# Attention and Hadamard feed-forward on eight cores: loads in more pieces, the mask applied by GpSimd to the exponentials, casts, norms and products moved between engines

## The edit

- The causal mask of the transposed scores is no longer added by a matmul. GpSimd limits the exponentials of the diagonal tiles to finite, non-negative values and multiplies them by a table of ones and zeros. The mask of the scores for the row maxima stays.
- The cast of the middle part goes from VectorE to ScalarE. The normalization of x is done by ScalarE for the second to fourth piece; GpSimd computes minus mean times reciprocal deviation for it. The product of the context with the reciprocal denominators goes from VectorE to GpSimd.
- A partition of x holds two adjacent rows of the array, and one of W_Q's load likewise; the copy out of the transposes restores the order. W_up, W_gate, W_down and the residual's x come in two loads each, and the gate and up matmuls wait for the half that they use.
- The planner's constants (windows, loads' order, slack, bank caps) and the warm-up matmuls (34 before, 31 after) are others, so the order of the work is another too.

```diff
-    "project": [(-3567.5, -1502.2), (-182.5, -1463.4), (741.5, -6437.2), (2549.5, 1601.8)],
-    "values": [(723.8, 3380.0), (-2146.6, -1029.8), (1709.7, 1091.4), (-655.5, 1197.0)],
-    "maxima": [(968.7, -3075.2), (45.9, -5299.5), (213.3, -2183.1), (-1342.6, 27.6)],
-    "scores": [(-614.6, -3186.3), (-961.4, -1325.8), (-243.9, 1608.1), (1144.7, -3584.2)],
-    "context": [(-2551.1, -1104.1), (-1085.1, -222.8), (-1689.3, 3690.6), (994.6, -2157.6)],
-    "ffn": [(2567.9, 576.6), (203.1, 2362.6), (1374.4, 405.5), (1255.8, -3186.2)],
+    "project": [(-2716.3, -7090.4), (-4755.5, -5249.6), (-2039.4, -4227.4), (770.5, 2447.9)],
+    "values": [(4114.1, 7404.9), (849.2, 1882.0), (3346.6, -2175.7), (-11329.3, -11286.3)],
+    "maxima": [(-2127.0, -4553.6), (-395.1, -4784.5), (-1874.1, -555.9), (-73.4, 797.2)],
+    "scores": [(-2436.5, -4409.8), (-2119.3, -2154.1), (491.1, 1522.9), (501.7, -1173.9)],
+    "context": [(-3948.9, 2114.9), (-1796.6, 5687.2), (-11156.0, 1610.0), (-664.4, -1717.4)],
+    "ffn": [(3746.0, 7282.6), (1213.6, 3744.3), (545.0, 5518.8), (-2083.0, -11067.4)],
 }
-FOLD_FROM, FOLD_STEP = 947.1, 993.6
-MIX_FROM, MIX_STEP, LATER_FROM, D_FROM = -369.3, -31.4, 15.4, -555.6
-EARLY = [("x load", 0), ("id load",), ("uq load",), ("wdkv load",), ("x load", 2), ("x load", 1), ("x load", 3), ("kv load",), ("h load",), ("uv load",), ("ones load",), ("mask load",)]
-LATER_STEP = 6.4
-IDENT_FROM = -233.6
-STAY = 1355.7
-SLACK = {"PE": 20.0, "ACT": 53.0, "DVE": 52.0, "Pool": 233.0, "SP": 5.025964243e+16, "FFN": 1000000000.0}
+FOLD_FROM, FOLD_STEP = 1815.3, 140.1
+MIX_FROM, MIX_STEP, LATER_FROM, D_FROM = -405.1, -248.2, -212.4, -468.8
+EARLY = [("x load", 0), ("id load",), ("uq load",), ("x load", 1), ("x load", 2), ("wdkv load",), ("mask load",), ("x load", 3), ("uv load",), ("kv load",), ("ones load",), ("h load",)]
+LATER_STEP = 22.1
+IDENT_FROM = 394.2
+STAY = 947.8
+SLACK = {"PE": 23.0, "ACT": 186.0, "DVE": 111.0, "Pool": 272.0, "SP": 1670911.0, "FFN": 1000000000.0}
...
-WARM_UP = {("xt", 0): 14, ("xt", 1): 7, ("xt", 2): 1, ("ckv", 1): 2, ("k", 1, 0): 5, ("v", 1, 0): 5}
+WARM_UP = {("xt", 0): 9, ("xt", 1): 5, ("xt", 2): 2, ("ckv", 0): 2, ("q", 1, 0): 5, ("wq",): 3, ("v", 0, 0): 2, ("v", 1, 0): 1, ("v", 2, 0): 1, ("v", 3, 0): 1}
...
-CAPS = {"sa": 4, "st": 3, "gu": 6, "pv": 4}
+CAPS = {"sa": 4, "st": 4, "gu": 7, "pv": 3}
...
+    if kind == "clip":
+        return [("exp",) + rest + (0,), ("keep",)]
...
-    key_tiles = x_keys.rearrange("(a t p) d -> a p t d", p=P, t=TK)
+    key_tiles = x_keys.rearrange("(a p t) d -> a p t d", p=P, t=TK)
...
-                    sp.dma_start(xr[:], own_rows).then_inc(xr_loaded, 16)
+                    i, = rest_
+                    sp.dma_start(xr[:, 2 * i:2 * i + 2], own_rows[:, 2 * i:2 * i + 2]).then_inc(xr_loaded[i], 16)
...
-                    sp.dma_start(w_q_sb, w_q.rearrange("(t p) c -> p t c", p=P)).then_inc(uq_loaded, 16)
+                    sp.dma_start(w_q_sb.rearrange("p (w t) c -> p w t c", w=2), w_q.rearrange("(w p t) c -> p w t c", w=2, p=P)).then_inc(uq_loaded, 16)
...
-                if kind == "w load":
-                    sp.dma_start(wug[:, :, 0:J], w_up_t.rearrange("(t p) j -> p t j", p=P)).then_inc(w_loaded[0], 16)
-                if kind == "g load":
-                    sp.dma_start(wug[:, :, J:2 * J], w_gate_t.rearrange("(t p) j -> p t j", p=P)).then_inc(w_loaded[1], 16)
+                if kind in ("w load", "g load"):
+
+                    i, (jp,) = ("g load", "w load").index(kind), rest_
+                    cols, columns = slice(J // JPS * jp, J // JPS * (jp + 1)), (w_gate_t, w_up_t)[i].rearrange("(t p) j -> p t j", p=P)
+                    sp.dma_start(wug[:, :, (J, 0)[i]:(J, 0)[i] + J][:, :, cols], columns[:, :, cols]).then_inc(w_loaded[i][jp], 16)
                 if kind == "d load":
-                    sp.dma_start(wd[:], w_down_t.rearrange("(t p) c -> p t c", p=P)).then_inc(d_loaded, 16)
+                    i, = rest_
+                    tiles = slice(JT // 2 * i, JT // 2 * (i + 1))
+                    sp.dma_start(wd[:, tiles], w_down_t.rearrange("(t p) c -> p t c", p=P)[:, tiles]).then_inc(d_loaded, 16)
...
+                if kind == "keep":
+
+                    pool.wait_ge(mask_loaded, 16)
+                    nc.gpsimd.tensor_scalar(keep[:], mask_t, 0.0, None, ALU.is_ge).then_inc(keep_ready, 1)
+                if kind == "clip":
+
+                    qt, quad, kt = rest_
+                    if n == 0:
+                        pool.wait_ge(keep_ready, 1)
+                    wait_taken(pool, "st", qt, quad, *last_scores(qt, kt))
+                    slot, first = probs_slot(qt, quad, kt)[0], first_query(qt, kt)
+                    diagonal = probs[:, slot, :, first:first + G]
+                    nc.gpsimd.tensor_scalar(diagonal, diagonal, FINITE, 0.0, ALU.min, ALU.max).then_inc(clipped, 1)
+                    pool.wait_ge(clipped, 2 * n + 1)
+                    nc.gpsimd.tensor_tensor(diagonal, diagonal, keep[:].unsqueeze(1).broadcast_to((P, QUAD, G)), ALU.mult).then_inc(clipped, 1)
+                if kind == "share":
+
+                    qt, quad = rest_
+                    pool.wait_ge(denominators_ready, n + 1)
+                    blocks = turned[:, qt, quad].rearrange("p (t w) -> p t w", w=32)
+                    both = turned[:, qt, 2 * (quad // 2)].rearrange("p (t i w) -> p t i w", i=2, w=DH)[:, :, quad % 2]
+                    nc.gpsimd.tensor_tensor(both, blocks[:, :, 0:DH], rden[:, qt, quad].unsqueeze(2).broadcast_to((P, WIDTH // 32, DH)),
+                                            ALU.mult).then_inc(ctx_scaled, 1)
...
-                    root("ln1", slice(TK * a, TK * (a + 1)))
+                    tiles = slice(TK * a, TK * (a + 1))
+                    if a:
+                        nc.gpsimd.tensor_scalar(minus_mean1[:, tiles], mv["ln1"][:, tiles, 0], -1.0, None, ALU.mult).then_inc(scaled_mean, 1)
+                    root("ln1", tiles)
+                    if a:
+                        pool.wait_ge(scaled_mean, 2 * rooted_ln1 + 1)
+                        pool.wait_ge(rooted["ln1"], n + 1)
+                        nc.gpsimd.tensor_tensor(minus_mean1[:, tiles], minus_mean1[:, tiles], rstd["ln1"][:, tiles], ALU.mult)\
+                          .then_inc(scaled_mean, 1)
+                        rooted_ln1 += 1
...
-                    nc.scalar.activation(xT[:, :, CK * a:CK * (a + 1)], src[:].rearrange("p (c n) -> p c n", c=DT), ACT.Copy)\
+                    in_order = src[:].rearrange("p (c t n) -> p c n t", c=DT, t=TK)
+                    nc.scalar.activation(xT[:, :, CK * a:CK * (a + 1)].rearrange("p c (n t) -> p c n t", t=TK), in_order, ACT.Copy)\
...
+                if kind == "cast":
+                    wait_taken(act, *rest_)
+                    nc.scalar.activation(part_of(rest_, 1), rest[:, n % 2], ACT.Copy).then_inc(part_ready[1], 1)
+                if kind == "ln1 apply":
+                    a, = rest_
+                    act.wait_ge(scaled_mean, 2 * (n + 1))
+                    for t in range(TK * a, TK * (a + 1)):
+                        nc.scalar.activation(xk[:, t, :], xk[:, t, :], ACT.Identity, bias=minus_mean1[:, t:t + 1],
+                                             scale=rstd["ln1"][:, t:t + 1]).then_inc(xn_ready[a], 1)
...
-                    dve.wait_ge(psum_taken[bank], before + 1)
-                    nc.vector.tensor_copy(part_of(rest_, 1), rest[:, n % 2]).then_inc(part_ready[1], 1)
...
-                    done = step_done(nc.vector.reciprocal(rden[:, qt, quad], blocks[:, :, DH]))
-                    dve.wait_ge(dve_done, done)
-                    both = turned[:, qt, 2 * (quad // 2)].rearrange("p (t i w) -> p t i w", i=2, w=DH)[:, :, quad % 2]
-                    ctx_scaled[rest_] = step_done(nc.vector.tensor_tensor(
-                        both, blocks[:, :, 0:DH], rden[:, qt, quad].unsqueeze(2).broadcast_to((P, WIDTH // 32, DH)), ALU.mult))
+                    nc.vector.reciprocal(rden[:, qt, quad], blocks[:, :, DH]).then_inc(denominators_ready, 1)
...
-                    first, heads, masks = first_query(qt, kt), heads_shared(qt, kt), kt >= DIAGONAL[qt]
+                    first, heads = first_query(qt, kt), heads_shared(qt, kt)
                     width = WIDTH - first
                     for i in range(heads):
                         at = QUAD * quad + h + i
                         last = nc.tensor.matmul(dst[:, width * i:width * (i + 1)], k_stack[0:KM, kt // TK, at, P * (kt % TK):P * (kt % TK + 1)],
-                                                q_stack[0:KM, qt, at, first:WIDTH], start=(i == 0), stop=not masks, skip_group_check=True)
-                    if masks:
-                        diagonal = dst[:, 0:heads * width].rearrange("p (h n) -> p h n", h=heads)[:, :, 0:G]
-                        last = nc.tensor.matmul(diagonal, ident16[:], mask_t.unsqueeze(1).broadcast_to((P, heads, G)),
```

(57 more changed lines are left out.)

46 lines of the change are left out of this document (30 added, 16 removed).

## The computation

```python
def reference(L0_attn_x, ...):
    def _L0_attn_ref(x, W_DQ, W_UQ, W_DKV, W_UK, W_UV, W_O, b_O):
        c_q = jnp.einsum('bnc,qc->bnq', x, W_DQ)
        q = jnp.einsum('bnq,dq->bnd', c_q, W_UQ)
        c_kv = jnp.einsum('bnc,kc->bnk', x, W_DKV)
        k = jnp.einsum('bnk,dk->bnd', c_kv, W_UK)
        v = jnp.einsum('bnk,dk->bnd', c_kv, W_UV)
        # 16 heads of 16; SCALE = 4
        scores = jnp.einsum('bhqd,bhkd->bhqk', q, k) / SCALE
        scores = jnp.where(causal, scores, -jnp.inf)
        attn = jax.nn.softmax(scores, axis=-1)
        ctx = jnp.einsum('bhqk,bhkd->bhqd', attn, v)
        return jnp.einsum('bnd,cd->bnc', ctx, W_O) + b_O

    def _L0_ffn_ref(input, SU_ug, SU_dp, Wscale_ug, Wscale_dp, W_up, W_gate, W_down):
        x = fwht(x * SU_ug) / SCALE
        x_up = x @ W_up.T * (Wscale_ug[:INTER] * SCALE)
        x_gate = x @ W_gate.T * (Wscale_ug[INTER:] * SCALE)
        x = jax.nn.silu(x_gate) * x_up
        x = fwht(x * SU_dp) / SCALE
        return x @ W_down.T * (Wscale_dp * SCALE)

    x = x + _layernorm(_L0_attn_ref(_layernorm(x), ...))
    x = x + _layernorm(_L0_ffn_ref(_layernorm(x), ...))
    return x        # x is (4, 1024, 256) float32, INTER = 1024
```

## The kernel as it stood

| | |
|---|---|
| time, median of 3 runs | 160.9 us (160.54 to 162.65) |
| the profiled execution's own time | 161.62 us |
| its span on the slowest core | 159.8 us (cores: 155.1 to 159.8) |
| TensorE matmul busy | 146.6 us, 92% |
| VectorE busy | 104.6 us, 65% |
| ScalarE busy | 70.0 us, 44% |
| GpSimd busy | 42.4 us, 27% |
| transferred | 12.02 MB |

### One profiled run, no edit

The page is one execution under the profiler, slowest core; times in us unless marked ns, Lnnn a source line. Parts: engine busy times, 40 slices in busy tenths (PEclk is TensorE's granted clock), DMA queues, the critical chain, the costliest instruction groups (busy, mean ns, idle before and its releaser), DMA issues.

```text
span 159.8 us, 4595 instructions; the slowest of 8 cores (155.1 to 159.8 us)
## 1 busy us (share of the span) xinstructions
PE 146.6 (92%) x1862; PEld 116.2 (73%) x1862; DVE 104.6 (65%) x269; ACT 70.0 (44%) x178; POOL 42.4 (27%) x69
## 2 busy tenths in 40 slices
PE   7889999599996959999999999999999999999970
PEld 2365558485735645599788869999989999899950
DVE  2368629899996865798999999465411445743452
ACT  3123541612854744214492617839688424002200
POOL 1209779898318210032400000002100003110011
PEclk9999999999999996899999999999999999999999
DMA  4988754553276996003000000000000000010001
GB/s 94 210 232 270 200 158 122 159 138 101 29 138 155 259 332 127 0 4 98 7 4 0 4 0 4 2 6 2 4 4 0 4 4 0 0 66 4 0 33 35
DMA packets 13018, 12.02 MB, mean 75 GB/s; under 512 B 1694, under 2 KB 12350, under 8 KB 12990
## 3 DMA queue, kind: packets, MB, share of 16 engines
q1 hardware_dynamic: 12996, 11.72, 28.3%
HBM read 6.16 MB, written 0.52 MB: 42 GB/s over the span
## 4 chain that ended last, share of the span: by engine, by line
PE 63%; SPq 19%; DMA 8%; issue 5%; ACT 1%; DVE 1%; POOLq 0%; POOL 0%; DVEq 0%; ACTq 0%
PE psum_X L1390 19%; SPq L832 15%; PE psum_X L1350 10%; PE psum_X L1331 10%; PE psum_X L1305 7%; PE psum_X L1402 7%; DMA probs<-w_q 4%; PE psum_X L1375 2%; DMA q_stack<-max_parts 2%; PE psum_X L1360 2%; PE psum_X L1335 2%; DMA few_rows<-b_o 2%; SPq L839 1%; PE psum_X L1216 1%; PE psum_X L1312 1%
## 5 line engine op out<-in xcount | busy, mean ns | idle before, releaser
L1080 DVE TENSOR_REDUCE row_max<-psum_X 128x1 f32<-128x512 f32 (+3 forms) x76 | 44.5, 651 | 2.6 <-PE psum_X L1305 1.6
L991 ACT ACTIVATE probs<-psum_X 128x512 f32<-128x512 f32 x80 | 37.7, 573 | 15.8 <-PE psum_X L1331 15.0
L1390 PE MATMUL psum_X<-hx,wug 128*128 128x128 f32 x256 | 32.5, 278 | 0.0
L1390 PEld LDWEIGHTS psum_X<-hx,wug 128*128 128x128 f32 x256 | 30.3, 192 | 1.2 <-issue 0.9
L1331 PE MATMUL psum_X<-q_stack,k_stack 99*128 99x128 bf16 (+1 forms) x320 | 23.1, 214 | 0.9 <-DMA q_stack<-max_parts 0.6
L1331 PEld LDWEIGHTS psum_X<-q_stack,k_stack 99*128 99x128 bf16 x320 | 19.8, 98 | 4.1 <-issue 2.1
L1305 PE MATMUL psum_X<-k_stack,q_stack 96*64 96x512 bf16 (+1 forms) x160 | 21.1, 357 | 1.2 <-DMA q_stack<-q_parts 1.1
L1350 PE MATMUL psum_X<-probs,v_ones 128*32 128x128 f32 (+1 forms) x640 | 18.8, 266 | 1.8 <-issue 1.8
L1350 PEld LDWEIGHTS psum_X<-probs,v_ones 128*32 128x32 f32 x640 | 16.4, 111 | 4.3 <-issue 3.1
L1018 ACT ACTIVATE tanh_g<-psum_X,ffn_constants 128x128 f32<-128x128 f32 x32 | 9.1, 369 | 20.8 <-PE psum_X L1390 20.8
L857 POOL TENSOR_TENSOR rstd_lna<-var_eps_lna,minus_half 128x1 f32<-128x1 f32 x4 | 2.2, 558 | 52.9 <-DVE var_eps_lna L1042 52.9
(11 more groups left out here) (95 smaller groups left out, 185.7 us busy)
## 6 DMA issues: line engine op xcount, KB each, us to landing
k_stack<-k_parts SPq DMA_DIRECT2D x24, 128.0 KB, 2.4
q_stack<-q_parts SPq DMA_DIRECT2D x24, 64.0 KB, 2.7
xk<-x_keys SPq DMA_DIRECT2D x4, 256.0 KB, 6.7
wd<-w_down_t SPq DMA_DIRECT2D x1, 1024.0 KB, 6.0
wug<-w_up_t SPq DMA_DIRECT2D x1, 1024.0 KB, 9.5
wug<-w_gate_t SPq DMA_DIRECT2D x1, 1024.0 KB, 12.2
probs<-w_q SPq DMA_DIRECT2D x1, 512.0 KB, 6.7
xr<-x_own SPq DMA_DIRECT2D x1, 512.0 KB, 5.9
```

Source lines behind the costliest of these rows:

```text
L991: nc.scalar.activation(probs[:, slot, h:h + heads, first:WIDTH], scores, ACT.Exp, scale=DH ** -0.5)\
L1080: nc.vector.tensor_reduce(of[:, columns], src[:, 0:pairs * keys].rearrange("p (i n) -> p i n", i=pairs), AX_X, ALU.max).then_inc(psum_take ...
L1390: last = nc.tensor.matmul(psum[bank][:, WIDTH * jj:WIDTH * (jj + 1)], wug[:, c, j0:j0 + P], hx[:, qt, c], start=(c == 0), stop=(c == DT - 1))
```

## Timing with the edit

Change in run time: -2.8%.

The changed kernel takes 0.9716 times the time of the kernel before, 95% interval 0.9665 to 0.9766: 2.8% faster. With the 161.1 us of the runs of before beside it, that is 156.5 us. The plain median of its four runs is 158.2 us, because two of them were disturbed on one die; the ratio leaves those out. The profiled execution took 157.2 us.

What follows compares the result with a forecast made beforehand. Until about 50 us the chain of waits runs mostly through W_Q's load and SyncE; from 60 us TensorE is busy without a gap. 160.9 - 3.0 + 0.5 - 0.5 - 0.8 + 0.6 - 1.2 = 156.5 us, range 153.3 to 160.3.

Steps and rivals of the forecast that it cites:

- The mask matmuls: On TensorE, 32 matmuls adding the causal mask to the transposed scores go; 2% of the chain, about 3.2 us, 3.0 taken off.
- later context products: Context products start about 1.5 us later after each diagonal exponential, mostly covered by other streams' matmuls; 0.5 us added.
- a removed matmul is worth its issue time: From 60 us TensorE is busy without a gap, so each matmul removed there saves its issue time.
- GpSimd has room: GpSimd, nearly idle from 60 us on, can take 32 pairs of operations of 1.3 to 1.5 us, some 45 us.
- VectorE's relief: VectorE loses some 7 us of products, casts and normalizations; TensorE doesn't wait at 80 to 90 us, so only about 0.5 us gained.
- Longer pieces and more loads: Longer contiguous pieces of x and W_Q save 0.8 us; five more loads cost SyncE issue time, plus 0.6 us.
- The stall from 56 to 60 us: TensorE idles 1.8 us while weights load, then its clock falls to 0.67; other placing of loads may save 1.2 us.

## Looking back

### Why the prediction was right in its sum and wrong in its steps

The prediction was 156.5 us, within 153.3 to 160.3, and the ratio gives 156.5 us. The steps behind that agree with the runs less well, and that the sum came out to the tenth is luck: the term for VectorE was far too small, and terms for loads and a stall, whose named causes the runs don't bear out, filled its place.

- **The mask matmuls, 3.0 us less 0.5 us for later context products.** The size was right for the changed kernel: with the 32 matmuls added to it again, beside GpSimd's operations, it took 0.9891 of the time before instead of 0.9716, 2.8 us more (1.1 to 4.5 by the intervals). The step that a removed matmul is worth its issue time failed for the kernel before: with only those matmuls left out it took 0.9975 of its time, with an interval that spans no change and ends at a gain of 1.2 us. Half of the 32 run ahead of the gate and up matmuls, where TensorE waited for others; the first gate or up matmul started at 68.4 us with and without the mask. The cores of that run also lost more clock, a mean of 0.989 against 0.993. What the later context products cost was not measured.
- **GpSimd has room.** The prediction looked from 60 us on. It is right behind 65 us, where GpSimd was busy 33 to 36 of the 85 us up to 150, and not ahead of it. Its 32 pairs took 36.2 us where 45 were estimated, and it was busy 83.6 us instead of 42.4; but from 30 to 65 us it was busy 31.0 of 35 us in the mean over the cores, against 16.8 before. It has 1% of the chain of waits on the slowest core and 14%, 8% and 7% on three others, on the first of these most of it the mixing of W_down. No run took the pairs off GpSimd, so their price is open.
- **VectorE's relief, 0.5 us.** This is the step that failed most. The prediction looked at 80 to 90 us, where VectorE is 96% busy before and after and TensorE never waits, and took the rest to be like it. With the 12 casts and 16 products back on VectorE, in the changed order, the kernel took 0.9890 of the time before, 2.8 us more than the changed one (1.8 to 3.9 by the intervals): the term was sized at a fifth. VectorE then held 21% of the chain of waits on the slowest core instead of 4%, and from 60 to 70 us TensorE was busy 8.5 us instead of 10.0 on a core at full clock in that stretch. The work moved was under-sized too: 7 us were estimated, and VectorE's busy time fell by 9.5 us, from 104.6 to 95.1.
- **Longer pieces and more loads, 0.8 us less and 0.6 us more.** With the loads whole and the old layouts the changed kernel took 0.9722 of the time before against 0.9716. That fits a sum of 0.2 us, but the two terms were not told apart. x landed in a median of 6.65 us over the cores with either layout, W_Q in 6.15 and 6.0 us, so the landing that the 0.8 us were taken for isn't seen. The prediction priced the load of W_Q by its 4% of the chain of waits; with the loads whole it had 5% of the slowest core's chain in the changed order, and the time was the same.
- **The stall from 56 to 60 us, 1.2 us.** The stall went on the slowest core: TensorE is busy 4.00 of those 4 us, against 2.21. In the mean over the cores it is busy 3.7 us, against 2.9, so some of it stays. The cause named, other placing of the loads, isn't borne out for the loads' pieces, since with whole loads TensorE was busy 4.00 us there on every core. Their place in the order can't be told from the rest of the order. The low clock behind the stall, 0.67, stood on that one core: another was idle as long and kept 1.00.

The main cause of the measured 2.8% is that two engines were relieved together, in an order chosen for it. TensorE loses 32 matmuls and VectorE some 9 us of casts and products; giving back either one alone costs 2.8 us of the 4.6 us (161.1 x 0.0284). The chains of waits from 30 to 65 us show why one relief isn't enough. With the mask matmuls back and VectorE still relieved, TensorE has over 80% of that chain on seven of eight cores. With the casts and products back and the matmuls still gone, VectorE's row maxima alone have 28% to 33% on all eight, and VectorE is busy 33.3 of the 35 us instead of 30.9. And in the kernel before, with the matmuls left out and VectorE loaded as it was, the gain was 0.4 us. The two prices add up to 5.6 us, more than the gain, but their intervals are too wide to show that they overlap. Nor is it shown whether VectorE's relief or the new order is what lets the matmuls count: what the order is worth with neither relief was not measured. The order doesn't carry over by itself: the kernel before with the planner's constants of the changed one took 181.9 us, and the changed kernel with the constants of before 185.5 us.

VectorE's casts and products have a second price, which the prediction left out. With the 12 casts and 16 products back on VectorE and GpSimd busy about twice as long as before, VectorE's product of two SBUF tensors rose on one core from a mean of 233 to 332 ns (225 to 234 and 297 to 332 ns over all cores) and its cast of keys from 416 to 528 ns, one product taking 0.77 instead of 0.22 us beside a GpSimd product of 0.70 us. The Trainium skill, page "GPSIMD Engine Reference", section "8. Key points", says that GpSimd shares its SBUF interfaces with VectorE, with contention for VectorE's instructions in a two-port mode or with two SBUF inputs; the trace agrees for the product. The row maxima, which read PSUM, kept 649 to 653 ns.

### What to carry to other kernels

Price a removed operation only in stretches where its engine is the one waited for: the same 32 matmuls were worth 0.4 us in one kernel and 2.8 us in another. A busy share read in one stretch says nothing of another, for the engine that is relieved and for the one that takes the work; look for the engine that ends the waits ahead of the steady part. When GpSimd gets more work, VectorE's SBUF-to-SBUF operations can get slower, so try moving them away too, and lay out the order anew, since an order chosen for other work cost 13% to 15% here. Read a difference between two kernels on all cores: here the slowest cores' loads seemed to land 1 us apart, and the medians of eight cores did not.

### What the runs showed that had not been expected

- VectorE's short operations on SBUF can take longer by about a whole GpSimd operation: with the casts and products back on VectorE, on one core, a product took 224 ns at least and 774 ns at most, a cast of 128x256 elements of the keys 293 ns at least and 1190 ns at most. In the kernel before the most were 361 and 711 ns. Only for the product was the GpSimd operation beside it read.
- The product of 128x64 elements took 291 ns on GpSimd and 233 ns on VectorE. The Trainium skill, page "GPSIMD Engine Reference", section "4.1 Engine selection", advises VectorE for elementwise work and puts GpSimd at about twice its time for two inputs; here the ratio was 1.25 for this small size. The slower engine was the better place as far as the runs tell: with the products, and the casts that went to ScalarE, back on VectorE the kernel took 2.8 us more. The products weren't moved alone.
- Less work on TensorE went with less clock: with only the mask matmuls left out of the kernel before, the mean granted clock over cores and runs was 0.989 instead of 0.993. Every one of five such runs had a mean of 0.988 to 0.990; of twelve runs of the kernel before, eleven had 0.991 or more.
